# Seven block products instead of eight in the second layer of three batches, with each batch as two separate phases

## The diff under test

fc2 of batches 1, 2 and 3 is computed by seven block products for eight, too; fc2 of batch 0 stays plain. For this a batch is no longer interleaved: first all of fc1 of the batch with the attention of the batch before (`phase_one`), then all of its fc2 (`phase_two`). The sums of hidden tiles are made on GpSimd (`second_of`, `t3`), the sums of the weights too (`sum_round`), and the summed, split weights go to HBM and come back per unit. The loop over the batches is written out.

TensorE:

```diff
+ORDER1 = [(P1, 0), (P5, 0), (P4, -1), (P6, 0), (P3, 0), (P2, 0), (P7, 0)]
+ORDER2 = [P1, P2, P6, P5, P7, P3, P4]
+STEPS = len(ORDER2) * PAIRS
+            def phase_one(b):
                 for p in range(PAIRS):
-                    step(kind, b, p)
-                for u in range(HC):
-                    for oc in range(OC):
-                        fc2(kind, b, HC - 2 + u, oc)
-                    for task, pos in BODIES[kind]["u", u, 0]:
-                        job(kind, b, "u", task, pos)
+                    for k, (i, back) in enumerate(ORDER1):
+                        if p + back >= (b == 0):
+                            product(b, p + back, i)
+                        if b > 0:
+                            for task in POST.get((p, k), []):
+                                job(b, task)
+                product(b, PAIRS - 1, P4)
+
+            def phase_two(b):
+                for n in range(STEPS - 2):
+                    for o in range(2):
+                        fc2(b, n, o)
+                    if b == NB - 1 and n == STEPS - 4:
+                        job(NB, ("attn", 1))
+                for o in range(2):
+                    fc2(b, STEPS - 2, o)
+                    fc2(b, STEPS - 1, o)
...
+            plain_pair()
+            phase_one(0)
+            plain_fc2()
+            for b in range(1, NB):
+                phase_one(b)
+                phase_two(b)
```

Each step `n` of `phase_two` needs one hidden tile (or sum of tiles), split by ScalarE and VectorE into a ring of four:

```diff
-HSR = 3
+HSR = 4
+            def split_h(b, n):
+                ready_h(b, act, n)
+                if n >= HSR:
+                    act.wait_ge(fc2_done, fc2_all(b, n - HSR))
...
+                hi(hs[:, n % HSR, 0, :], h_of(b, n)).then_inc(hshi, 1)
```

The first phase of batch 0 on ScalarE, and its end:

```diff
+                    snap(b, p, P5)
+                    if b == 0:
+                        split_w1(p + 1, 0)
+                        split_w1(p, 3)
...
+                if b == 0:
+                    split_w1(PAIRS, 3)
+                    for n in range(W2R):
+                        split_w2(n)
+                split_h(b, 0)
+                split_h(b, 1)
+                gelu(b, PAIRS - 1, Q21)
```

The weights of fc2 in sums, in rounds that lie in the first phases (batch 1 has eight rounds, batches 2 and 3 four each):

```diff
+ROUND_AT = {1: {(1, 6): (0, 0), (2, 4): (0, 1), (3, 6): (0, 2), (4, 3): (0, 3), (5, 0): (1, 0), (5, 4): (1, 1), (6, 1): (1, 2), (6, 5): (1, 3)}}
+ROUND_AT[2] = ROUND_AT[3] = {(2, 4): (1, 0), (4, 3): (1, 1), (5, 3): (1, 2), (6, 3): (1, 3)}
+            def split_round(number):
...
+                act.wait_ge(exsum_done, 4 * number)
+                wait(act, ex_out, 16 * (number - 1))
+                hi(kept_tiles(0, 4)[:, :, 0, :], exraw[number % 2][:, 2:4, :].rearrange("p k (a n) -> p (k a) n", a=2)).then_inc(exhi, 1)
+                hi(kept_tiles(4, 10)[:, :, 0, :], exsum[:, 0:3, :].rearrange("p k (a n) -> p (k a) n", a=2)).then_inc(exhi, 1)
+            def put_round(number):
+                b, own, r = ROUND_BY[number]
+                sp.wait_ge(exlo, number)
+                sp.dma_start(exs[b if own else 0, r], w2c[:, :, :].rearrange("p s n -> p (s n)")[:, 0:5 * 4 * P].bitcast(f32)
+                             ).then_inc(ex_out, 16)
```

In the tail the rows 512 to 1023 of the last batch are transposed too, on ScalarE ahead of the last tanh:

```diff
-TAIL_ACT = [("x1", oc) for oc in range(OC)] + [
-    ("xn", 0), ("attn",), ("xn", 1), ("xn", 2), ("full", 0), ("xn", 3), ("expE",), ("expS",), ("expF",), ("expD",),
+TAIL_ACT = [("x1", 0, 2), ("x1", 0, 3), ("xn", 4), ("xn", 5), ("xn", 6), ("xn", 7),
+    ("xn", 0), ("attn", 0), ("xn", 1), ("xn", 2), ("full", 0), ("xn", 3), ("expE",), ("expS",), ("expF",), ("expD",),
```

More of the change, by code:

```diff
@@ L66 @@
 PLAIN_W = [A11, A21, A12, A22]
-UNITS = 2 * HC
+PLAIN_Q = [Q11, Q21, Q12, Q22]
 WARM = 8
-FILLS_BEFORE = {("stats",): 2, ("bc", 0): 4}
-W2R = 4
-HSR = 3
[L77 to L104, removed]
@@ L151 @@
[L151 to L173, removed]
@@ L176, in at, with numbered, fc1_order @@
[L176 to L189, removed]
+def numbered(keys):
+    return {key: n + 1 for n, key in enumerate(keys)}
+def fc1_order(b):
+    out = []
+    for p in range(PAIRS):
+        for k, (i, back) in enumerate(ORDER1):
+            if p + back >= (1 if b == 0 else 0):
+                out.append(((p, k), p + back, i))
+    return out + [((PAIRS, 0), PAIRS - 1, P4)]
@@ new lines @@
+UNIT_DMAS = lambda b, u: 1 if ORDER2[u // 4] in (P1, P2) else 2
+W2_IN = {}
+for slot_ in range(W2R):
+    landed_ = 0
+    for b_ in range(1, NB):
+        for u_ in range(slot_, STEPS // 2, W2R):
+            landed_ += 16 * UNIT_DMAS(b_, u_)
+            W2_IN[b_, u_] = landed_
+ROUNDS = numbered((b, s, r) for b in range(1, NB) for s, r in sorted(
+    ROUND_AT[b].values(), key=lambda round_, at={v: k for k, v in ROUND_AT[b].items()}: at[round_]))
+LAST_ROUND = {b: max(n for (b_, _, _), n in ROUNDS.items() if b_ == b) for b in range(1, NB)}
@@ new lines @@
+ROUND_BY = {n: key for key, n in ROUNDS.items()}
+JOB = {}
+BANK_TURNS = {}
+for b_ in range(NB):
+    if b_ < NB - 1:
+        tasks_ = [task for place in sorted(POST) for task in POST[place] if task[0] in BANK]
+        banked_ = [(task, JOB_BANKS[i % len(JOB_BANKS)]) for i, task in enumerate(tasks_)]
+    else:
+        banked_ = EARLY + LATE
+    for task_, bank_ in banked_:
+        JOB[b_, task_] = (len(JOB) + 1, bank_, BANK_TURNS.get(bank_, 0))
+        BANK_TURNS[bank_] = BANK_TURNS.get(bank_, 0) + 1
@@ L192, in build, with jobs_on @@
+def jobs_on(bank, b):
+    return max(turn + 1 for (b_, _), (_, bank_, turn) in JOB.items() if bank_ == bank and b_ <= b)
 def build(nc, x, tok_e, tok_t, fc1_w, fc2_w, exp_w, exp_b, W1, biases, out):
@@ L290, in build @@
-        x1e = nc.alloc_sbuf_tensor_at("x1e", [P, 2, OC, TT], f32r, offset=begins["hst"] + CH * TT * 4)
-        x1he, x1le = x1e[:, 0, :, :], x1e[:, 1, :, :]
+        xhead = [hst[:, 12 + i, :] for i in range(4)]
+        wSf = over("Ws", "wSf", 2)
+        wS = wSf[:, :, :].rearrange("p a (j n) -> p (a j) n", j=2)
+        w1raw = [x1T[:, 2 * i:2 * i + 2, :].rearrange("p a (j n) -> p (a j) n", j=2) for i in range(2)]
+        b12h, b12l = xnl[:, 0:2, :], xnl[:, 2:4, :]
+        W1raw = over("Bs", "W1raw", 1)[:, 0, :]
@@ new lines, in x1_tiles @@
+        def x1_tiles(b, t):
+            if b == NB:
+                return [[s[:, (4 * t + oc) // 2, (4 * t + oc) % 2, :] for oc in range(OC)] for s in (xch, xcl)]
+            return [[s[:, 4 * t + oc, :] for oc in range(OC)] for s in (xnh, xnl)]
+        xfull = {c: hst[:, i, :] for c, i in zip(range(CH), (9, 3, 7, 11, 0, 4, 1, 5))}
+        rows_a, rows_b = over("xch", "rows_a", 6, skip=8), over("xcl", "rows_b", 2, skip=8)
+        last_rows = [rows_a[:, c, :] for c in range(6)] + [rows_b[:, c, :] for c in range(2)]
@@ new lines, in load_round @@
+            def load_round(number):
+                b, own, r = ROUND_BY[number]
+                wait(sp, exlo, number - 2)
+                tiles = slice(4 * r, 4 * r + 4)
+                first = fc2_w[:, tiles, own * P:own * P + P]
+                second = (exp_w[bass.ds(experts[b], 1)][:, :, tiles, :].rearrange("o p n k -> (o p) n k") if own else
+                          fc2_w[:, tiles, 2 * P:3 * P])
+                for i, rows in enumerate((first, second)):
+                    for k in range(2):
+                        sp.dma_start(exraw[number % 2][:, 2 * i + k, :].rearrange("p (a n) -> p a n", a=2), rows[:, k::2, :]).then_inc(ex_in[number % 2], 16)
@@ new lines, in put_row, with first_phase @@
+                sp.dma_start(out[b - 1, c * P:(c + 1) * P, :], rows).then_inc(out_put[POOL_ORDER.index(c) % OUTS], 16)
+            def first_phase():
+                for p in range(PAIRS):
+                    if 0 < p and p + 2 <= PAIRS:
+                        sp.wait_ge(w1lo, W1N[p, 3])
+                        load_w1raw(p + 2)
+                    elif p == 0:
+                        sp.wait_ge(w1lo, 4)
+                        load_w1raw(2)
+                    if p == 0:
+                        put_w1(1, 0)
+                        put_w1(1, 1)
+                        put_w1(1, 2)
+                        put_w1(1, 3)
+                        put_w1(2, 0)
+                    else:
+                        if p > 1:
+                            put_w1(p + 1, 0)
+                            put_w1(p, 3)
+                        put_w1(p + 1, 1)
+                        put_w1(p + 1, 2)
+                    if p == PAIRS - 2:
+                        for n in range(4):
+                            load_w2raw(n, experts[0])
+                    if p == PAIRS - 1:
+                        for j in range(4):
+                            load_x(0, 0, j)
@@ new lines, in second_of @@
+            def second_of(b):
+                for u in range(STEPS // 2):
+                    if u >= 13 and u - 13 < 2:
+                        sp.wait_ge(hslo, hs_count(b, 24 + u - 11))
+                        load_residual(b, 1, u - 11)
+                    if u == 19:
+                        sp.wait_ge(hslo, hs_count(b, 35))
+                        load_residual(b, 0, 2)
+                    if u == 22:
+                        sp.wait_ge(hslo, hs_count(b, 43))
+                        load_residual(b, 0, 3)
```

(182 more changed lines are left out.)

1415 lines of the change are left out of this document (662 added, 753 removed), and 3 rows, old and new, of the table POST.

## What the kernel has to compute

```python
# layer 0: a shared MLP whose last 128 outputs come from the batch's own expert
h = gelu(einsum('bnd,hd->bnh', x, fc1_w) + fc1_b)              # 512 -> 2048
shared = einsum('bnh,sh->bns', h, fc2_w) + fc2_b               # 2048 -> 384
expert_x = einsum('bnh,bph->bnp', h, experts_w[i]) + experts_b[i]   # 2048 -> 128
x = x + concatenate([shared, expert_x])
# layer 1: attention with one score per row and one of three masks per batch
scores = einsum('bsa,a->bs', tanh(x @ W1 + b1), v)
p = softmax(where(mask, scores[:, None, :], -1e30))
x = x + einsum('bjl,bld->bjd', p, x) / cnt
```

## The kernel as it stood

| what | value |
|---|---|
| median time | 772.03 us |
| the profiled execution: span | 769.8 us |
| TensorE matmuls busy | 760.3 us (99%), 3474 records |
| VectorE, ScalarE, GpSimd busy | 397.2, 390.0, 135.1 us |
| chain that ended last | PE 93% |
| moved by DMA | 176.94 MB, mean 230 GB/s |
| granted TensorE clock | 9 tenths or more in all 40 slices |

### One profiled run, no edit

One profiled execution on the slowest core, in us unless ns is written; L12 is line 12 of the kernel. 1 busy time (PEld: TensorE's weight loads), 2 busy tenths in 40 slices (PEclk: granted clock), 3 DMA queues, 4 the chain that ended last, 5 costly groups with the idle time before them and its releaser, 6 DMA issues.

```text
span 769.8 us, 11532 instructions
## 1 busy us (share of the span) xinstructions
PE 760.3 (99%) x3474; PEld 622.6 (81%) x3474; DVE 397.2 (52%) x691; ACT 390.0 (51%) x678; POOL 135.1 (18%) x200
## 2 busy tenths in 40 slices
PE   8999999999999999999999999999999999999996
PEld 6788888888888888888888888888888888888875
DVE  6955667572445332755445433285355533336766
ACT  6856665553546523554446632445354663244645
POOL 3273230400011121320001022050000202205002
PEclk9999999999999999999999999999999999999999
DMA  6899898877874558868786466886787556688642
GB/s 219 288 345 328 306 343 270 280 231 223 247 215 151 178 191 273 272 196 253 216 231 208 148 193 216 275 265 185 234 263 215 177 166 223 208 286 239 192 136 110
DMA packets 130716, 176.94 MB, mean 230 GB/s; under 512 B 10064, under 2 KB 97632, under 8 KB 130656
## 3 DMA queue, kind: packets, MB, share of 16 engines
q1 hardware_dynamic: 130496, 176.20, 72.7%
q0 software_dynamic: 160, 0.01, 0.0%
HBM read 136.33 MB, written 39.85 MB: 229 GB/s over the span
## 4 chain that ended last, share of the span: by engine, by line
PE 93%; issue 2%; ACT 1%; DVE 1%; DMA 1%; SPq 1%; POOL 0%; POOLq 0%; ACTq 0%
PE y L803 15%; PE y L805 15%; PE y L804 15%; PE hA L803 7%; PE hA L805 7%; PE hA L804 7%; PE hF L803 6%; PE hF L805 5%; PE hF L804 5%; PE j L910 2%; DMA xrb<-in_x 1%; PE j L875 1%; PE j L872 1%; PE j L873 1%; PE j L966 1%
## 5 line engine op out<-in xcount | busy, mean ns | idle before, releaser
L803 PE MATMUL y<-hs,w2c 128*128 128x512 f32 x512 | 200.5, 392 | 0.0
L805 PE MATMUL y<-hs,w2c 128*128 128x512 f32 x512 | 199.4, 389 | 0.0
L804 PE MATMUL y<-hs,w2c 128*128 128x512 f32 x512 | 199.3, 389 | 0.0
L803 PEld LDWEIGHTS y<-hs,w2c 128*128 128x128 f32 x512 | 96.1, 188 | 20.6 <-issue 1.0
L805 PEld LDWEIGHTS y<-hs,w2c 128*128 128x128 f32 x512 | 96.1, 188 | 20.1
L804 PEld LDWEIGHTS y<-hs,w2c 128*128 128x128 f32 x512 | 96.2, 188 | 19.7
L803 PE MATMUL hA<-xch,w1c 128*128 128x512 f32 x252 | 99.7, 395 | 1.5 <-DVE xcl L1377 0.7
L805 PE MATMUL hA<-xch,w1c 128*128 128x512 f32 x252 | 98.5, 391 | 0.0
L804 PE MATMUL hA<-xcl,w1c 128*128 128x512 f32 x252 | 98.4, 391 | 0.0
L1094 ACT ACTIVATE hst<-hst,bcol 128x512 f32<-128x512 f32 x62 | 43.9, 721 | 85.2 <-DVE hst L1583 85.2
L1377 DVE TENSOR_TENSOR hs<-gb,hs 128x512 fp32r<-128x512 f32 x64 | 43.9, 717 | 62.4 <-ACT hs L1040 62.4
(11 more groups left out here) (298 smaller groups left out, 1110.0 us busy)
## 6 DMA issues: line engine op xcount, KB each, us to landing
w2c<-w2s SPq DMA_DIRECT2D x114, 384.0 KB, 3.6
w1c<-w1s SPq DMA_DIRECT2D x24, 768.0 KB, 4.4
w2c<-exs SPq DMA_DIRECT2D x114, 128.0 KB, 4.1
w1c<-w1s SPq DMA_DIRECT2D x48, 256.0 KB, 3.5
w1c<-w1s SPq DMA_DIRECT2D x24, 512.0 KB, 4.1
x1T<-in_x SPq DMA_DIRECT2D x32, 256.0 KB, 5.8
w1s<-w1c SPq DMA_DIRECT2D x8, 768.0 KB, 4.5
w2s<-w2c SPq DMA_DIRECT2D x16, 384.0 KB, 4.4
```

What stands on the lines that cost most here:

```text
L803: nc.tensor.matmul(ps, ah, bh, start=first, stop=False, skip_group_check=onto)
L804: nc.tensor.matmul(ps, ah, bl, start=False, stop=False, skip_group_check=onto)
L805: return nc.tensor.matmul(ps, al, bh, start=False, stop=last, skip_group_check=onto)
```

## On the chip

The kernel now needs 16.4% more time.

The changed kernel takes 899.1 us (median of 4 runs, 893.9 to 902.0) against 771.8 us for the kernel before on the same chip: ratio 1.164, 95% interval 1.160 to 1.168. The forecast was 759 us, faster. The profiled execution has a span of 891.0 us beside 769.8 us, so 121.2 us have to be found.

A forecast was written before the change was run, and what follows sets the result against it. The prediction took TensorE, busy 99% of the span, to bound the kernel. Its terms summed as 772 - 33 + 10 + 10 + 3 + 3 = 765 us; with some waits overlapping or covered, the likeliest was 759 us, range 745 to 769.

The forecast's parts named there:

- TensorE bounds the kernel: Wherever the change acts, TensorE, busy 99% of the span, sets the time; a matmul costs 0.2275 us there.
- 144 matmuls less at 0.2275 us: fc2 of three batches, seven products for eight: 48 matmuls saved in each, -32.8 us in all.
- The weight rounds and loads of batch 1: Batch 1: eight weight rounds and fc1 loads want over 350 GB/s for 60 us; 3 us reach TensorE through ScalarE's order.
- Where fc1 passes to fc2: End of fc1: last add, gelu and first split outlast a 1.37 us product; 1.6 us in three batches, 5 in batch 0.
- the four durations in this sum: Last product's add, gelu and first split at fc1's end: 0.69, 0.71, 0.64, 0.70 us, together 2.7 us and hand-overs.
- Within fc2 VectorE has about 1.15 us of work in a step of 1.37 us: fc2: 0.70 us of split plus loads of x and evictions, just under the step.
- The way to slower that the forecast named: VectorE at 85% in fc2 and transfers in batch 1 fall a tenth of 290 us behind: about 785 us; slower 0.09.
- Batch 0 idles 10 us for its weight sums: Batch 0: pair 4 wants the sums near 50 us, GpSimd begins at 57.4 us; about 10 us of idle TensorE.
- The tail gains 3 us for four more chunks: Tail: four more transposed chunks on ScalarE ahead of the tanh, 3 us.

## Review

### Why the prediction was wrong

The main cause of the outcome: as long as fc2 lay between the products of fc1, every dependent chain on the other engines (the copy of a finished product out of its bank, addition, gelu, attention, transfers of weights) had TensorE work to hide behind. The change took that work out of the fc1 phases and put more work on the other engines there, and now TensorE stops at their queues, each of which works in order. The three fc1 phases take 89 us more than the same matmuls took before. Five edits of order (the weights of fc1's last product loaded first, the last mask made early, the attention's `sums` two products later, GpSimd's row additions ahead of its sums of weights, the weight rounds of batch 1 further apart), with no work taken away, brought the kernel from 899.1 to 844.3 us, 45 us of it in these phases. The other 44 us of the 89 are, in that kernel, 30 us of shorter waits and 14 us of matmuls slowed behind them. No run separates the lost cover from the added work: a kernel with the two phases apart and fc2 still plain was not tried.

The second cause is contention of GpSimd's sums with VectorE in fc2, 37 us by the phases: with these sums narrowed to 8 columns, and so most of that sum left out, the kernel took 865.6 us for 899.1, and on top of the order edits 806.4 for 844.3 us. Against both stand the 32.8 us that the scheme saves.

Point by point:

- TensorE bounds the kernel, and 144 matmuls less at 0.2275 us are 32.8 us: right as far as it goes. Without the contention the first fc2 phase takes 76.7 us, and 336 x 0.2275 us are 76.4. The error was to go on as if TensorE stayed the bound after its cover was taken away.
- The weight rounds and loads of batch 1 reach TensorE by 3 us through ScalarE's order, and the fc1 phases of batches 2 and 3 get nothing at all: this is the step that failed, 3 us for 89. The forecast took TensorE's 99% busy as the sign that it would stay the bound, weighed transfers against their limit, and did not walk through the queues: what stands in order before the instruction that TensorE waits for. In the changed kernel 6.2 us in each batch lie behind the attention's logits, gelus and table load; 3.8, 8.3 and 6.1 us behind a wait for a store in the DMA queue; 5.2, 3.1 and 3.1 us behind sums of weights in GpSimd's queue. Bandwidth, which the forecast named, was not what held those loads: the whole kernel moved less than before, and with fc1's last weights loaded first, the same bytes otherwise, it took 886.8 us.
- Where fc1 passes to fc2, 1.6 us in each of batches 1 to 3 and 5 us in batch 0: right for batch 0, where TensorE waited 4.5 us. In the other three the passage cost nothing, as TensorE had just stood still for the last product's weights; with those loaded first it cost 0.5 to 1.0 us. (Of the four durations in this sum the rows named show two; the page of the kernel before has 0.69 us for the add and 0.72 for the gelu, where 0.71 was put.)
- Within fc2 VectorE has about 1.15 us of work in a step of 1.37 us, so it just keeps up: the term was mis-sized, because 0.70 us for a split was taken from a kernel in which GpSimd was busy for 18% of the span and hardly at all beside these splits. With GpSimd at work the split took 0.97 us in the mean and 1.77 us when it started early in a sum. VectorE's busy time came to 78.7 us in 56 steps, 1.41 us a step; it was busy for 20.0 us of 20 in the middle of the phase, and the phase took 92 us instead of 76. With the sums narrowed it came to 57.7 us, 1.03 us a step, so without contention the forecast's 1.15 was on the safe side. The way to slower that the forecast named was of this kind, but it had a flat tenth, 29 us, for this and for the transfers over all batches, without the contention; added to its 759 us that is 788, not the 785 it wrote.
- Batch 0 idles 10 us for its weight sums and 5 us at its end: TensorE idled 15.8 us in batch 0 for 3.2 before, 12.6 us more and so near it, but partly by luck, since the parts differ. GpSimd's constants ended at 50.9 us, not at 57.4 us as before, and the stall for the sums was 2.7 us, not 10; 4.5 us came at the passage to fc2 as forecast, the rest mostly in two waits of 2.2 and 1.7 us for split weights at the head.
- The tail gains 3 us for four more chunks: it gained 14.9 us. 8.3 us of them came from the mask, whose load the change had moved behind the last fc2 matmul (with the load put ahead of the last fc2 phase's other transfers, and nothing else changed, the kernel took 890.8 us). The whole diff has that move; it was not followed. The term itself was about right: 3.4 us of idle time stay behind the additional chunks.
- The clock was not thought of at all. It was at 9 tenths or more in every slice before. Now it averages 0.953 over 891 us, which is 42 us of full-speed time (0.047 x 891), some of it during the stalls themselves and the rest paid in matmuls at 0.43 us apart. The runs speak for a consequence of the stalls and not for a cause of its own: with the order edits, which leave the work as it is, it is back at 0.979 over 842.9 us, 18 us. The Trainium skill, "TensorE: Matmul & The Clock Gate", section "HAM oscillation — how this bites in real kernels", describes that a wait for data throttles the array and the next tile starts cold; this trace agrees, 0.43 us from start to start after the 8.27 us stall and 0.23 us otherwise.

What stays open: with the sums narrowed and the order edits in, the kernel took 806.4 us, 34.6 us above the kernel before, and so 67 us above what the saved matmuls promise. The fc1 phase of batch 1, with its double number of weight rounds, is still 12 us longer than those of batches 2 and 3 (122.7 for 110.5 and 110.1 us, where 99.9 would do), and there are short waits in all phases; they were not tried one by one. Whether the scheme could win with GpSimd's sums done in full and placed elsewhere is not shown: 806.4 us is the time of a kernel that leaves most of them out.

### What to carry to other kernels

Before work is taken off the engine that bounds a kernel, ask what that work was covering: list, for each instruction that the engine will now reach earlier, everything that stands before its producer in that producer's in-order queue, DMA queues included, and compare with the new distance in time. Shares of busy time do not answer this, since ScalarE and VectorE were at about half in both kernels (51 and 52% before, 49 and 58% after). And take the duration of an operation from a stretch in which its neighbours do what they will do after the change.

### What the runs showed of the hardware that was not expected

A VectorE tensor_tensor with both inputs in SBUF that starts while GpSimd runs a 128 x 512 tensor_tensor does not slow down by a share but waits for the end of it: 79 of the 84 such VectorE operations in the changed kernel's trace ended 0.53 to 0.57 us after the GpSimd one, and they took 1.77 us instead of 0.69 us where they had started 0.45 us into it. The other way round, the GpSimd operation takes 1.67 to 1.74 us instead of 1.29 us when such a VectorE one was running at its start. A VectorE operation that reads one input from PSUM is not held up: the additions of fc1 (from banks hA and hF) took 0.69 us during the same kind of GpSimd operation, in both kernels. The Trainium skill, "SBUF — State Buffer", section "SBUF: two separate sides", says the same: the port pair is "an exclusive lock, not a bandwidth split", and it names VectorE operations with two SBUF inputs among those that need it; this trace agrees, with 1.77 us for two SBUF inputs and 0.69 us with one.

The trace of the kernel before had the effect already, small enough to be missed: GpSimd's 24 additions of 128 x 512 there met no VectorE tensor_tensor with two SBUF inputs, but 21 of the 22 VectorE subtractions that started during one of its shorter tensor_tensors ended 0.55 us after it, and took up to 1.23 us. Here one ends at 40.98 us, 0.54 us after the sum that ends at 40.44:

```profile
39.49 0.95 POOL L681 TENSOR_TENSOR stagel<-stagel,stageh 128x256 f32<-128x256 f32 x1
39.93 1.05 DVE L1377 TENSOR_TENSOR w2c<-stageh,w2c 128x512 fp32r<-128x512 f32 x1
```

A forecaster who asks what GpSimd's new sums will do to VectorE can read the price there.

A change of activation table took 1.28 us on ScalarE each time, here in the middle of a chain on which TensorE waited. And a wait for the store of 1280 KB of summed weights let its queue go on only 6.2, 8.3 and 6.2 us after the issue of the store in the three batches (528.8 to 537.1 us in batch 2).
